# Five ternary weight tiles made in the first stage instead of inside heads 0 to 4

### What is the reference?

```python
# B, T, C = 8, 2048, 2048; H, KVH, DH = 8, 2, 256
xn = layernorm(x)
q, k, v = rope(xn @ Wq), rope(xn @ Wk), xn @ Wv          # 8 query heads on 2 key/value heads
p1 = softmax(causal(q @ k.T / 16))
p2 = softmax(causal(qp[:, None] * kp[None, :]))          # qp, kp: first three elements of q, k with a direction
attn = ((1 - hs) * p1 + hs * p2) @ v @ Wo                # hs: one scale for each head
thr = 0.7 * mean(abs(weight), axis=-1)                   # a threshold for each of 2048 output rows
tern = where(weight > thr, 1, where(weight < -thr, -1, 0))
out = x + attn + xn @ tern.T + bias
```

### What does the change do?

Tiles 2, 4, 6, 0, 8 and 10 are made in this order in the first stage and around the queries of head 0. They use three places for the float weights and three for the ternary result, in room that the first stage doesn't use otherwise (one buffer of the normalized block moves to `qf` for that). All but tile 0 are stored to DRAM as bf16. In heads 0 to 4 the loads of the float tile in slots 6 and 7, the sum in slot 8 and the four passes in slots 9 to 12 are gone; in slot 9 one DMA reads the ternary tile back into `tern`. Heads 5 and 6 (tiles 12 and 14) and all odd tiles stay as they were.

```diff
+EARLY = (2, 4, 6, 0, 8, 10)
+ORDER = EARLY + tuple(o for o in range(NT) if o not in EARLY)
+TNO = {o: n for n, o in enumerate(ORDER)}
+WF_HOME = {o: 0 for o in range(NT)}
+WF_HOME.update({4: 1, 0: 1, 10: 2})
+TERN_HOME = {o: 0 for o in range(NT)}
+TERN_HOME.update({6: 1, 8: 2, 10: 1})
+STORED = [o for o in EARLY if o != 0]
...
     if 1 <= qt <= 5:
         return 2 * h + 1, qt - 2
-    if 8 <= qt <= 12 and h < H - 1:
+    if 8 <= qt <= 12 and h < H - 1 and 2 * h + 2 not in EARLY:
         return 2 * h + 2, qt - 9
...
-    return {6: (2 * h + 2, 0), 7: (2 * h + 2, 1), 13: (2 * h + 3, 0), 14: (2 * h + 3, 1)}.get(qt)
+    if qt in (6, 7):
+        return None if 2 * h + 2 in EARLY else (2 * h + 2, qt - 6)
+    return {13: (2 * h + 3, 0), 14: (2 * h + 3, 1)}.get(qt)
...
+    tern_dram = nc.dram_tensor("tern_dram", [NCH, 128, C], BF16, kind="Internal").ap()
...
-        xn = [over("xn0", C, BF16, "eg1"), over("xn1", C, BF16, "xy0")]
+        xn = [over("xn0", C, BF16, "eg1"), over("xn1", C, BF16, "qf")]
+        wfh = [wf, over("wf_xy", C, F32, "xy0"), over("wf_pt", C, F32, "pt")]
+        ternh = [tern, over("tern_p0", C, BF16, "ptb"), over("tern_p1", C, BF16, "ptb", 4096)]
...
             def turn_tern(o):
-                sp.wait_ge(v_q, 5 * o + 5)
+                if o in STORED:
+                    sp.wait_ge(d_tl, 16 * (o // 2))
+                else:
+                    sp.wait_ge(v_q, 5 * TNO[o] + 5)
...
+            def store_tern(o):
+                gp.wait_ge(v_q, 5 * TNO[o] + 5)
+                gp.dma_start(out=tern_dram[o], in_=ternh[TERN_HOME[o]][:]).then_inc(d_ts[TERN_HOME[o]], 16)
...
             for q in range(4):
                 load_wq(0, q)
+            gp.wait_ge(a_norm, 6)
             for q in range(2):
-                gp.wait_ge(a_norm, 9 + q)
+                load_wf(2, q)
+            gp.wait_ge(a_norm, 8)
+            for q in range(2):
+                load_wf(4, q)
+            store_tern(2)
+            for q in range(2):
+                load_wf(6, q)
+            store_tern(4)
+            for q in range(2):
                 load_wf(0, q)
+            store_tern(6)
+            for q in range(2):
+                load_wf(8, q)
+            for q in range(2):
+                load_wf(10, q)
+            store_tern(8)
+            for q in range(2):
+                load_wf(1, q)
             copied(gp, JOB[("KP", 3)])
             gp.dma_start(out=kp_dram, in_=kprow[0:H, :]).then_inc(d_kp, 16)
-            for q in range(2):
-                load_wf(1, q)
+            store_tern(10)
...
+                if qt == 9 and 2 * h + 2 in STORED:
+                    gp.wait_ge(d_qf, 16 * (2 * h + 2))
+                    if h == 0:
+                        for k in range(3):
+                            gp.wait_ge(d_ts[k], 16 * len([o for o in STORED if TERN_HOME[o] == k]))
+                    gp.dma_start(out=tern[:], in_=tern_dram[2 * h + 2]).then_inc(d_tl, 16)
...
+            STEPS_AT = {8: [(2, 0), (2, 1)], 9: [(2, 2), (2, 3)],
+                        11: [(4, 0)], 12: [(4, 1), (4, 2)], 13: [(4, 3)],
+                        14: [(6, 0)], 15: [(6, 1)], 16: [(6, 2), (6, 3)],
+                        17: [(0, 0), (0, 1)], 18: [(0, 2), (0, 3)]}
             for tt in range(NT + 3):
...
-                if 14 <= tt < 18:
-                    ternary(0, tt - 14)
+                for o, k in STEPS_AT.get(tt, ()):
+                    ternary(o, k)
             for kv in range(2):
                 rope(("k", 3, kv))
+                for k in (2 * kv, 2 * kv + 1):
+                    ternary(8, k)
...
             rope(("q", 0, 0))
+            for k in range(2):
+                ternary(10, k)
 
             copied(ve, JOB[("KP", 3)])
             ve.tensor_tensor_scan(cmx[0:H, :], kprow[0:H, :], kprow[0:H, :], -3.0e38, ALU.max, ALU.max
...
             for tb in range(1, 3):
                 rope(("q", 0, tb))
+                if tb == 1:
+                    for k in (2, 3):
+                        ternary(10, k)
...
-                if tt == 13:
-                    row_sum(0)
+                if tt in (7, 10, 14, 16):
+                    row_sum({7: 2, 10: 4, 14: 6, 16: 0}[tt])
...
             for mth in range(4):
                 pair_copy(("k", 3, mth // 2), mth % 2)
+                if mth == 0:
+                    row_sum(8)
+            row_sum(10)
```

More of the change, by code:

```diff
@@ L146, in end_job, with nth @@
     return ("QP",) + pair if pair else None
+EARLY = (2, 4, 6, 0, 8, 10)
[6 more added lines that the diff above has]
+STORED = [o for o in EARLY if o != 0]
+def nth(o, homes, among):
+    return len([w for w in among if TNO[w] < TNO[o] and homes[w] == homes[o]])
 def tern_step(s):
@@ L368, in build_program @@
         d_wq = sem("d_wq")
-        d_wf = sem("d_wf")
+        d_wf = [sem(f"d_wf{k}") for k in range(3)]
+        d_ts = [sem(f"d_ts{k}") for k in range(3)]
+        d_tl = sem("d_tl")
         d_cs = [sem(f"d_cs{k}") for k in range(4)]
@@ L449, in _ @@
             sp.wait_ge(p_turn, TURN[("x", NT - 1, 1)] + 1)
+            turn_tern(0)
             load_xT(0)
-            turn_tern(0)
             sp.wait_ge(d_kp, 16)
@@ L462, in turn_p @@
                     sp.wait_ge(p_job, JOB[("OV", unit(u - 8)[0], g2, 1)] + 1)
+                if u == 0:
+                    for k in (1, 2):
+                        sp.wait_ge(d_ts[k], 16 * len([o for o in STORED if TERN_HOME[o] == k]))
                 sp.wait_ge(v_pc, u + 1)
@@ L521, in load_wf @@
             def load_wf(o, q):
[L522 to L525, removed]
+                prev = [TNO[w] for w in ORDER if TNO[w] < TNO[o] and WF_HOME[w] == WF_HOME[o]]
+                if prev:
+                    gp.wait_ge(v_q, 5 * prev[-1] + 5)
+                elif WF_HOME[o] == 2:
+                    gp.wait_ge(p_job, JOB[("V", NT - 1)] + 1)
+                gp.dma_start(out=wfh[WF_HOME[o]][:, q * 1024:(q + 1) * 1024],
+                             in_=ap["WF"][o * 128:(o + 1) * 128, q * 1024:(q + 1) * 1024]
+                             ).then_inc(d_wf[WF_HOME[o]], 16)
+            def store_tern(o):
+                gp.wait_ge(v_q, 5 * TNO[o] + 5)
+                gp.dma_start(out=tern_dram[o], in_=ternh[TERN_HOME[o]][:]).then_inc(d_ts[TERN_HOME[o]], 16)
             def load_wo(i, q):
@@ L835, in ternary @@
             def ternary(o, k):
-                v0 = 5 * o
+                v0 = 5 * TNO[o]
+                w, t3 = wfh[WF_HOME[o]], ternh[TERN_HOME[o]]
                 lo = slice((k // 2) * 1024, (k // 2) * 1024 + 1024)
                 if k == 0:
-                    ve.wait_ge(a_abs, o + 1)
+                    ve.wait_ge(a_abs, TNO[o] + 1)
                     ve.tensor_scalar(thr[:, 1:2], thr[:, 0:1], 0.7 / C, None, ALU.mult).then_inc(v_q, 1)
@@ L843, in ternary @@
                 if k % 2 == 0:
-                    ve.tensor_scalar(tern[:, lo], wf[:, lo], -1.0, thr[:, 1:2], ALU.mult, ALU.is_gt).then_inc(v_q, 1)
+                    ve.tensor_scalar(t3[:, lo], w[:, lo], -1.0, thr[:, 1:2], ALU.mult, ALU.is_gt).then_inc(v_q, 1)
                 else:
-                    ve.scalar_tensor_tensor(tern[:, lo], wf[:, lo], thr[:, 1:2], tern[:, lo], ALU.is_gt, ALU.subtract
+                    ve.scalar_tensor_tensor(t3[:, lo], w[:, lo], thr[:, 1:2], t3[:, lo], ALU.is_gt, ALU.subtract
                                             ).then_inc(v_q, 1)
+            STEPS_AT = {8: [(2, 0), (2, 1)], 9: [(2, 2), (2, 3)],
[3 rows of a table added]
             for tt in range(NT + 3):
@@ L1004, in row_sum @@
             def row_sum(o):
-                ac.wait_ge(d_wf, 32 * (o + 1))
-                if o >= 1:
+                ac.wait_ge(d_wf[WF_HOME[o]], 32 * (nth(o, WF_HOME, ORDER) + 1))
+                if o not in EARLY:
                     ac.wait_ge(d_qf, 16 * o)
-                ac.activation(tern[:], wf[:], AF.Abs, accum_out=thr[:, 0:1]).then_inc(a_abs, 1)
+                elif nth(o, TERN_HOME, STORED) > 0:
+                    ac.wait_ge(d_ts[TERN_HOME[o]], 16 * nth(o, TERN_HOME, STORED))
+                if TNO[o] >= 1:
+                    ac.wait_ge(v_q, 5 * TNO[o] - 4)
+                ac.activation(ternh[TERN_HOME[o]][:], wfh[WF_HOME[o]][:], AF.Abs, accum_out=thr[:, 0:1]).then_inc(a_abs, 1)
             for tt in range(NT + 2):
```

### What does the profiler show before the change?

How to read it: one execution, slowest core, us unless ns; L and a number is a source line. 1 busy time by engine, 2 the same in 40 slices (tenths; PEclk the granted TensorE clock), 3 DMA queues, 4 the chain that set the end, 5 groups by cost and what they waited for, 6 DMA issues and landing times.

```text
span 1211.0 us, 18524 instructions; the slowest of 8 cores (1187.7 to 1211.0 us)
## 1 busy us (share of the span) xinstructions
PE 1075.7 (89%) x5416; PEld 507.0 (42%) x5416; DVE 750.7 (62%) x1557; ACT 540.1 (45%) x1110; POOL 155.9 (13%) x285
## 2 busy tenths in 40 slices
PE   0699998899989999999999999999976599999996
PEld 0355544344434444444444444444432244444442
DVE  1576636798778789778878778778856502122111
ACT  0544423476566477567566566566645400000000
POOL 2000000101101201111111111111110003112111
PEclk9999998999989999999999999999988799999998
DMA  9945102968968967966977976975696598975651
GB/s 172 260 149 181 53 18 74 165 128 170 162 124 161 160 149 158 173 148 130 192 165 143 189 183 120 179 176 94 171 160 114 102 351 182 222 231 156 156 157 70
DMA packets 228258, 189.11 MB, mean 156 GB/s; under 512 B 184504, under 2 KB 184632, under 8 KB 226112
## 3 DMA queue, kind: packets, MB, share of 16 engines
q1 hardware_dynamic: 202144, 108.18, 42.6%
q0 software_dynamic: 26016, 79.74, 28.4%
HBM read 122.83 MB, written 41.98 MB: 136 GB/s over the span
## 4 chain that ended last, share of the span: by engine, by line
PE 68%; DMA 10%; DVE 9%; issue 7%; ACT 2%; SPq 2%; DVEq 0%; POOL 0%; ACTq 0%; POOLq 0%
PE ps_j L626 13%; PE ps_t L626 11%; PE ps_s L753 9%; PE ps_j L753 5%; PE ps_t L753 5%; PE ps_t L730 5%; PE ps_s L712 4%; PE ps_s L626 4%; PE ps_s L713 4%; PE ps_s L612 3%; PE ps_j L730 3%; DMA y_dram<-xy 2%; DVE nmx L956 2%; DMA pt<-es 2%; DMA qf<-tern 2%
## 5 line engine op out<-in xcount | busy, mean ns | idle before, releaser
L956 DVE TENSOR_REDUCE nmx<-ps_s 128x1 f32<-128x128 f32 (+15 forms) x128 | 164.9, 1289 | 68.6 <-PE ps_s L715 68.5
L1058 ACT ACTIVATE eg<-kpb,nmg,qp 128x128 bf16<-128x128 bf16 (+14 forms) x120 | 148.7, 1239 | 40.3 <-DVE es L970 39.1
L712 PE MATMUL ps_s<-kT,qT 128*128 128x512 bf16 (+2 forms) x320 | 117.4, 367 | 43.9 <-ACT es L1071 42.0
L626 PE MATMUL ps_t<-xnT,qf 128*128 128x512 bf16 x512 | 119.1, 387 | 6.7 <-DMA qf<-tern 6.7
L626 PE MATMUL ps_j<-xnT,qf 128*128 128x512 bf16 x512 | 118.3, 385 | 5.4 <-DMA qf<-tern 5.4
L1071 ACT ACTIVATE es<-ps_s,nmx 128x1024 bf16<-128x1024 f32 x64 | 71.1, 1111 | 99.4 <-DVE nmx L956 90.6
L713 PE MATMUL ps_s<-kT,qT 128*128 128x512 bf16 (+2 forms) x320 | 114.8, 371 | 0.0
L626 PE MATMUL ps_j<-xnT,wq 128*128 128x512 bf16 x480 | 110.5, 384 | 0.0
L626 PE MATMUL ps_t<-xnT,wq 128*128 128x512 bf16 x480 | 110.2, 383 | 0.0
L970 DVE TENSOR_TENSOR es<-es,eg 128x128 bf16<-128x128 bf16 (+15 forms) x128 | 92.9, 725 | 13.3
L1076 ACT ACTIVATE es<-ps_s,nmx 128x128 bf16<-128x128 f32 (+3 forms) x64 | 47.3, 739 | 113.2 <-DVE nmx L956 90.0
(11 more groups left out here) (165 smaller groups left out, 1681.2 us busy)
## 6 DMA issues: line engine op xcount, KB each, us to landing
xt<-X SPq DMA_DIRECT2D x16, 1024.0 KB, 6.3
wf<-WF POOLq DMA_DIRECT2D x32, 512.0 KB, 7.9
xy<-XT SPq DMA_DIRECT2D x64, 256.0 KB, 5.0
y_dram<-xy POOLq DMA_DIRECT2D x64, 256.0 KB, 4.5
yb<-y_dram SPq DMA_DIRECT2D x64, 256.0 KB, 5.6
OUTT<-yb POOLq DMA_DIRECT2D x64, 256.0 KB, 4.6
wq<-WQ POOLq DMA_DIRECT2D x32, 256.0 KB, 8.0
ao_dram<-ao POOLq DMA_DIRECT2D x64, 128.0 KB, 4.1
```

Of the source, the lines that this page charges most:

```text
L626: m = pe.matmul(o, weight(c), xnT[:, x:x + 512], start=c == 0, stop=c == NCH - 1)
L712: pe.matmul(o, q0, kT[:, k0:k0 + w], start=True, stop=False)
L956: ve.reduce_max(nmx[s % 2][:], ps_s[:, b0:b0 + (s % NT + 1) * 128], AX.X, negate=True).then_inc(v_mx, 1)
L1058: ac.activation(e[:, 0:kl - 128], kpb[h % 2][:, 0:kl - 128], AF.Exp, bias=nmg[:, s:s + 1], scale=qp[:, s:s + 1], accum_out=sm[:, 3:4])
```

### How fast was the old version?

| | |
|---|---|
| median of 3 runs | 1213.0 us (1207.2 to 1357.34) |
| profiled execution | 1212.52 us, span of its slowest core 1211.0 us |
| TensorE busy | 1075.7 us, 89% |
| VectorE busy | 750.7 us, 62% |
| ScalarE busy | 540.1 us, 45% |
| chain that ended last | TensorE 68%, DMA 10%, VectorE 9%, issue 7%, ScalarE 2% |
| 60 to 150 us (first stage) | TensorE busy 90 of 90 us, VectorE 61.5, ScalarE 44.0 |
| 400 to 500 us (heads) | TensorE busy 93.3 of 100 us, VectorE 82.9, ScalarE 63.1 |

### What did the forecast say?

TensorE, busy for 93 of 100 us in the heads, was taken as the bound, so only its short waits could be won. 12 us off and 2 to 3 us back gave -9 to -10 from about 1211: 1202 us, range 1190 to 1214.

### Faster or slower?

Run time went down by 1.4%.

| | before | after |
|---|---|---|
| runs beside each other | 1207.2, 1209.9, 1213.0 us | 1191.6, 1195.5 us |
| profiled execution | 1212.52 us, span of its slowest core 1211.0 | 1195.47 us, span of its slowest core 1193.9 |
| mean span of the 8 cores in it | 1200.6 us | 1182.2 us |
| time after / time before | | 0.9862, interval 0.9815 to 0.9909 |

The change takes 1.4% off, about 17 us. Two more runs of the changed kernel and one of the kernel before, in which a die ran at a lower clock, are left out of the ratio.

What follows compares the result with a forecast made beforehand.

Steps and rivals of the forecast that it cites:

- a gain of 12 us in the heads: Heads: 6.4 us from a VectorE pass, 3 to 5 us from the clock, some 2 us from head 0's float tile.
- a loss of 2 to 3 us in the first stage: First stage's end: two passes ahead of the scan, two between the ropes; with the stores, 2 to 3 us come back.
- The fourth pass: Ternary tile's last VectorE pass, ahead of slot 13's maximum: taking it out of five heads wins 5 x 1.28 = 6.4 us.
- the clock's loss in about three: Granted clock 0.94 in stretches of heads 3 and 4, about 1.6 us each; three heads' such cost won, 3 to 5 us.
- The other passes and the sum: Remaining three passes and the sum, in slots where TensorE has work ahead: taking them out wins nothing.
- only head 0 waits for the float tile: Head 0: the chain waits 6.04 us for the float tile, of which TensorE feels some 2 us.
- The passes fit into the free 4 us of VectorE in each block: First stage: VectorE has about 4 us free per 7.8 us block, so passes fit while TensorE stays busy, except at the end.
- The strongest way to the other side: First stage and slot 9: 6 us lost in the first stage and 3 us in each of five heads, giving 1220 us.
- held-up copies in the first stage: First stage: passes and sums hold up the copies out of the banks that TensorE needs, 6 us.
- the read in slot 9 that holds up the stores behind it: Slot 9: the read, waited for on GpSimd's queue, delays the stores behind it; 3 us in each of five heads.

### Why was the prediction right in its direction and its range, and what it missed?

Forecast were 1202 us, in a range of 1190 to 1214, from a gain of 12 us in the heads and a loss of 2 to 3 us in the first stage. Measured were 1191.6 and 1195.5 us: 24 us gained in the heads and 6 us lost in the first stage. Both terms were half of what they are, and the errors partly cancelled. The net gain, about 17 us, is nearly twice the 9 to 10 forecast, and 1191.6 us lies only just above the lower end of the range: that the time fell inside it is in part luck.

The main cause of the outcome is that VectorE and ScalarE no longer have work of the ternary tile in their programs at two points of a head where TensorE has nothing else to do. The larger one is ScalarE's wait for the float tile. In slot 8 of the kernel before, ScalarE's program stood still for 1.65 to 4.86 us (heads 0 to 4, all cores) until that tile had landed, then made the sum, and slot 9's exponentials, for which TensorE waits, came after. With the load alone left out, slot 9 fell from 7.64 to 5.77 us, the value of the changed kernel, and heads 0 to 4 gave 12.4 us. With nothing left out and the second half of the load asked for one slot earlier, slot 9 fell to 5.56 us, so slot 9 was long by the wait and not by the work (slots 6 and 8 grew in that kernel, and heads 0 to 4 gave only 2.9 us). The smaller one is VectorE's fourth pass, ahead of slot 13's maximum: with the passes alone left out slots 13 and 14 fell from 15.4 to 13.4 us, again the changed kernel's value, and the heads gave 10.8 us.

Point by point:

- *The fourth pass, 1.28 us of VectorE behind the rope, is won in each of five heads, and with it the clock's loss in about three: 9.4 to 11.4 us.* Right in mechanism and size. Slots 13 and 14 together give 2.0 us in each of heads 1 to 4 and 1.6 us in head 0, 9.5 us in all. TensorE's wait fell from 2.18 to 0.98 us, nearly the length of the pass, and the rest, 3.6 us over the five heads, is the clock. But the rows that the clock's share was read from show in the main the other wait: in heads 3 and 4 the clock fell at 534.3 and 629.8 us, right after TensorE's wait ahead of slot 10's scores, and only in head 3 once more, at 561.6 us, behind the pass. That the share still fits is luck.
- *The other passes and the sum lie in slots where TensorE has work ahead, and win nothing; only head 0 waits for the float tile, 2 us.* This step failed. It priced the sum by itself, at nothing, and took the one DMA piece of the chain, in head 0, for the only wait. The chain shows only the path that ended last. The sum indeed costs nothing by itself (with no load to wait for, ScalarE made it and still idled 1.27 us); the first pass, ahead of slot 10's maximum, costs about 0.4 us a head, by slot 10's 6.07 us with the load left out against 5.67 in the changed kernel. But the wait ahead of the sum is in every head, and slots 8 to 10 gave 3.2 us in each of heads 1 to 4 and 1.2 us in head 0: 13.9 us where 2 were counted. Some 0.6 us a head of it are slot 8's, where six waits of TensorE for the transposed odd tile (1.1 to 5.4 us) are gone; with the load alone left out they were gone too. The waits of ScalarE for that DMA, 14.3 us in total on one core over five heads, stood in the profile of before.
- *The passes fit into the free 4 us of VectorE in each block, and the first stage loses only 2 to 3 us, at its end.* The end was nearly right: it lost 2.3 us, as two passes came between the last ropes, 1.6 us forecast. The walk over the blocks was taken as free, and this failed: it lost 3.7 us. The 4 us were misread: VectorE is busy for 61.5 of 90 us there, which leaves 2.5 us in 7.8, and by its timeline 3.5 us in a block without a rope of K and only 1.3 us in one with it. Nor is free time of use where the pass stands in the wrong order. In one block the first pass waits for ScalarE's sum of the same block, VectorE idled 4.46 us for it, and the next block's statistics were late. With that one pass moved to the next block 2.0 of the 3.7 us came back. In the step of 9.0 us two passes, 2.0 us, follow a rope, and TensorE waits 1.08 us for the copy; this is read from the trace, and no run tried it, nor the step of 8.2 us.
- *The strongest way to the other side: held-up copies in the first stage, and the read in slot 9 that holds up the stores behind it on GpSimd.* The first half came true, with 6 us as it said: in the walk TensorE waits for ScalarE's copies of `xnT`, which are late because VectorE's statistics are. The second didn't: TensorE's idle time in heads 1 to 4 fell to 2.0 us a head, nearly all of it ahead of the scores of slots 10 and 14, and slots 10 to 12, right behind the read, have no idle time.

### What carries over to other kernels?

Work on an engine that is not the bottleneck costs what it delays, not what it takes. Ask of each such instruction when its operand lands, and what stands behind it in that engine's program: here a sum of 1.9 us was free, and leaving out the load that it waited for gave 12 us, because the exponentials of the next slot stood behind it. A load that is late can be late because of the store ahead of it in its issuer's program; asking for it one slot sooner needs no rebuild of the kernel, but look at which transfer it then meets. Before moving work into free time, read that time block by block and not as a mean, and see that no operand is made in the same block.

### What did the runs show of the hardware?

In heads 1 to 4 of the kernel before, 2.1 us of 93.6 us a head were lost to the lower clock (half the speed, 1.2 in place of 2.4 GHz), and the place of the loss follows the waits. Over heads 0 to 4 of the 8 cores, 40 cases, TensorE waited 0.7 to 4.3 us ahead of slot 10's scores in 38, and 2.2 us ahead of slot 14's in all. The clock was at the lower level for a time in slots 8 to 12 in 20 and in slots 13 and 14 in 17. With the load alone left out the first wait was 0.7 to 0.9 us and the counts 0 and 19; with the passes alone left out the second was 0.97 us and the counts 18 and 0. In the changed kernel both waits are short, and the granted clock was 1.00 throughout slots 8 to 14 on every core. At the lower clock a matmul of the scores took 0.58 to 0.63 us in place of 0.38.

A transposing DMA of 512 KB (`qf` from `tern`) took 11.3 us from issue to landing in the heads of the kernel before (median, slowest core; 9.3 to 11.8 core by core), a plain load of 512 KB 8.6 us (6.9 to 8.6). In the changed kernel, where five loads of 1 MB fewer run in these heads, and five reads of 512 KB more, it was 8.5 us (7.6 to 9.5) and 8.2 us (8.1 to 9.4). The Trainium skill (Advanced Engine Details and Errata, X-Bar Transpose (TRN2)) calls transposing DMAs as fast as regular ones. The trace has the transpose a third slower before, and about level with the load after.
